# Attention-output flips behind the key or query projection of the second unit

**Profiler page.** The page is one execution under the profiler, slowest core; times in us unless marked ns, Lnnn a source line. Parts: engine busy times, 40 slices in busy tenths (PEclk is TensorE's granted clock), DMA queues, the critical chain, the costliest instruction groups (busy, mean ns, idle before and its releaser), DMA issues.

```text
span 4232.7 us, 82106 instructions; the slowest of 8 cores (4223.3 to 4232.7 us)
## 1 busy us (share of the span) xinstructions
PE 4105.8 (97%) x28322; PEld 2055.4 (49%) x28322; DVE 2441.0 (58%) x5877; ACT 2088.2 (49%) x2782; POOL 282.3 (7%) x198
## 2 busy tenths in 40 slices
PE   5999999999998799999999999999999999999998
PEld 2555555555554344444444444444444444444444
DVE  3666666666655556555555555555555555655554
ACT  2777677677665244444444444444444444444443
POOL 2011211222211000000000000000000000000000
PEclk9999999999998899999999999999999999999999
DMA  9555555555531500000000000000000000000000
GB/s 209 158 152 159 164 163 158 160 157 166 161 100 54 140 16 16 23 16 23 16 16 23 16 23 16 23 16 16 23 16 23 16 20 19 16 23 16 23 11 21
DMA packets 117086, 273.75 MB, mean 65 GB/s; under 512 B 10188, under 2 KB 51148, under 8 KB 116688
## 3 DMA queue, kind: packets, MB, share of 16 engines
q1 hardware_dynamic: 108368, 260.10, 20.2%
q0 software_dynamic: 8320, 8.39, 1.4%
HBM read 213.93 MB, written 62.91 MB: 65 GB/s over the span
## 4 chain that ended last, share of the span: by engine, by line
PE 95%; DVE 2%; issue 1%; ACT 1%; POOL 1%; DMA 0%; DVEq 0%; POOLq 0%; ACTq 0%; SPq 0%
PE PA L868 21%; PE W L309 11%; PE PC L839 10%; PE PE L848 10%; PE PF L848 10%; PE PD L839 10%; PE W L337 6%; PE W L325 5%; PE PB L819 3%; PE S L195 2%; PE AV L224 2%; PE W L233 2%; PE W L272 1%; PE AV L220 1%; PE W L255 0%
## 5 line engine op out<-in xcount | busy, mean ns | idle before, releaser
L868 PE MATMUL PA<-wd_sb,hqT 128*128 128x512 fp8e4 x4096 | 967.4, 379 | 3.0 <-ACT d_sb L1021 1.8
L868 PEld LDWEIGHTS PA<-wd_sb,hqT 128*128 128x128 bf16 x4096 | 379.3, 98 | 366.0 <-issue 3.3
L1042 ACT ACTIVATE hqT<-PB,cm 128x512 bf16<-128x512 f32 x512 | 350.0, 684 | 385.0 <-PE PB L819 385.0
L1030 ACT ACTIVATE gs_sb<-PD,czero,statsC 128x512 bf16<-128x512 f32 x256 | 199.7, 780 | 652.8 <-PE PD L839 648.6
L839 PE MATMUL PC<-wg_sb,xqT 128*128 128x512 fp8e4 x2048 | 485.5, 380 | 2.5 <-ACT xqT L1000 2.5
L1030 ACT ACTIVATE gs_sb<-PC,czero,statsC 128x512 bf16<-128x512 f32 x256 | 199.6, 780 | 581.3 <-PE PC L839 581.3
L848 PE MATMUL PF<-wu_sb,xqT 128*128 128x512 fp8e4 x2048 | 483.8, 379 | 0.5 <-DVE Hb L975 0.5
L848 PE MATMUL PE<-wu_sb,xqT 128*128 128x512 fp8e4 x2048 | 484.1, 379 | 0.0
L839 PE MATMUL PD<-wg_sb,xqT 128*128 128x512 fp8e4 x2048 | 483.8, 379 | 0.0
L975 DVE SCALAR_TENSOR_TENSOR Hb<-gs_sb,statsC,PF 128x512 bf16<-128x512 bf16 x256 | 190.4, 744 | 492.9 <-PE PF L848 492.9
L975 DVE SCALAR_TENSOR_TENSOR Hb<-gs_sb,statsC,PE 128x512 bf16<-128x512 bf16 x256 | 191.2, 747 | 421.8 <-PE PE L848 402.6
(11 more groups left out here) (145 smaller groups left out, 4746.9 us busy)
## 6 DMA issues: line engine op xcount, KB each, us to landing
xt<-x SPq DMA_DIRECT2D x64, 512.0 KB, 6.8
wld<-wg SPq DMA_DIRECT2D x64, 512.0 KB, 4.4
xr<-x SPq DMA_DIRECT2D x64, 512.0 KB, 7.5
wld<-wu SPq DMA_DIRECT2D x64, 512.0 KB, 4.6
wld<-wd SPq DMA_DIRECT2D x64, 512.0 KB, 4.3
y<-out_sb SPq DMA_DIRECT2D x64, 512.0 KB, 2.9
x1t<-x1d SPq DMA_DIRECT2D x64, 256.0 KB, 3.3
x1d<-x1s SPq DMA_DIRECT2D x60, 256.0 KB, 5.0
```

Source lines behind the costliest of these rows:

```text
L868: mm = t_.matmul(ps["PA"][:, 512 * hf:512 * (hf + 1)], h.hqT[c % 4][:, 128 * j:128 * (j + 1)], h.wd_sb[:, H * ic + 512 * hf:H * ic + 512 * ...
L1030: s_.activation(h.gs_sb[b % 2][:], h.gate_ps[b % 2], AF.Silu, scale=h.statsC[t % 4][:, 17:18], bias=h.czero[:]).then_inc(sem["silu"], 1)
L1042: s_.activation(h.hqT[c % 4][:], ps["PB"][:, 512 * (u % 2):512 * (u % 2) + 512], AF.Identity, bias=h.cm1536[:]).then_inc(sem["flip_e"], 1)
```

**Starting point.**

- time, median of 3 runs: 4233.71 us (4233.26 to 4234.67)
- time of the profiled execution: 4234.2 us
- its span on the slowest core: 4232.7 us (cores: 4223.3 to 4232.7)
- TensorE matmuls (PE) busy: 4105.8 us (97%)
- VectorE (DVE) busy: 2441.0 us (58%)
- ScalarE (ACT) busy: 2088.2 us (49%)
- 700 to 1000 us of the span: PE busy 294.98 of 300 us, DVE 190.42, ACT 211.59

**Computes.**

```python
def attn(x, Wq, Wk, Wv, Wo):
    q, k, v = (proj(Wq), proj(Wk), proj(Wv))
    scores = jnp.einsum('bnsd,bntd->bnst', q, k) * scale
    scores = jnp.where(mask[None, None], scores, -jnp.inf)
    attn = jax.nn.softmax(scores, axis=-1)
    out = jnp.einsum('bnst,bntd->bnsd', attn, v)
    out = out.transpose(0, 2, 1, 3).reshape(B, S, H)
    return jnp.einsum('bsh,oh->bso', out, Wo)

def ffn(x, w_gate, w_up, w_down):
    gate = jax.nn.silu(_bitlinear(x, w_gate))
    return _bitlinear(gate * _bitlinear(x, w_up), w_down)

x = x + _layernorm(attn(_layernorm(x), Wq, Wk, Wv, Wo))
x = x + _layernorm(ffn(_layernorm(x), w_gate, w_up, w_down))
```

**Change tried.** In unit 1 TensorE makes the key or query projection first and the two flips of AO behind it, ahead of the attention-times-values product; the order in which banks are taken follows. VectorE copies the flips to `AOT` behind its normalising of the output projection and the mask of the unit, instead of ahead of both.

```diff
@@ Plan.unit
-        if u == 1 and is_tile(T - 1):
-            self.take("o", T - 1, 0)
-            self.take("o", T - 1, 1)
         if u == 2 and is_tile(T):
             self.take("q0s", T)
...
         if is_tile(p):
             self.take("qk", p // 4, 4 * (p % 4) + u)
+        if u == 1 and is_tile(T - 1):
+            self.take("o", T - 1, 0)
+            self.take("o", T - 1, 1)
         if u < 2 and is_tile(p):
             self.take("v", p, u)
@@ tensor_a
-            if u == 1 and is_tile(T - 1):
-                t_.wait_ge(sem["normed"], 4 * T)
-                for g in range(2):
-                    flip(("o", T - 1, g), h.AO[:, 512 * g:512 * (g + 1)])
             if u == 2 and is_tile(T):
                 mini_scores(T)
...
                 mm.then_inc(sem["fill"], 1)
+            if u == 1 and is_tile(T - 1):
+                t_.wait_ge(sem["normed"], 4 * T)
+                for g in range(2):
+                    flip(("o", T - 1, g), h.AO[:, 512 * g:512 * (g + 1)])
             if u > 0 and is_tile(T):
                 values(T, u - 1)
@@ vector_a
             if u == 1:
-                if is_tile(T - 1):
-                    for g in range(2):
-                        ps, empty = filled(("o", T - 1, g))
-                        v.tensor_copy(h.AOT[:, 512 * g:512 * (g + 1)],
-                                      ps[:]).then_inc(empty, 1)
                 if is_tile(T - 2):
                     norm_o(T - 2, 128, h.pj[T % 2], h.statsB[T % 2])
...
             if is_tile(T):
                 mask(T, u)
+            if u == 1 and is_tile(T - 1):
+                for g in range(2):
+                    ps, empty = filled(("o", T - 1, g))
+                    v.tensor_copy(h.AOT[:, 512 * g:512 * (g + 1)], ps[:]).then_inc(empty, 1)
             if u == 3 and is_tile(T):
                 mini_sum(T)
```

**Effect.** The kernel now needs 0.76% more time.

The changed kernel takes 4265.96 us (median of 5 runs) against 4234.65 us for the kernel before on the same chip: a ratio of 1.0076, 95% interval 1.0062 to 1.009. It is slower by about 31 us. The forecast was 4233 us within 4224 to 4242.

The account below looks back on a forecast made before the run. The prediction took TensorE to bound the attention stage, where the change acts. Minus 9 us for the flips' wait and plus 9 us for the new bank wait summed to no change: 4233 us, range 4224 to 4242.

Parts of the forecast that it names:

- VectorE's two copies move behind the mask, where it has idle time: about 0: On VectorE in the attention stage: the AOT copies move behind the mask into idle time, costing about 0.
- the flips' wait for AO: On TensorE, mostly at turns between sequences: 10.7 us of waiting, shown 13 times; a projection ahead covers 9 us of it.
- the new bank wait for ScalarE: Values projection waits for ScalarE's eviction of the projection: 0.1 to 0.28 us later, say 0.17, over 52 tiles 9 us.
- The two terms of TensorE: On TensorE: 9 us gained from the flips' AO wait against 9 us lost to the values projection's bank wait; no change.

**Why the prediction was wrong.**

**The main cause.** The changed kernel is about 31 us slower because VectorE's mask in unit 1, a multiply of the exponentials by the mask, now starts while GpSimd runs its residual add (the normalised output projection `pj` plus the input), and is held up until the add is over: 2.05 us instead of 0.68 in an ordinary tile, and over 1 us 47 times up to 1250 us. Behind it on VectorE stand the two copies of the flips to `AOT` and the copy of the values projection to `Vt`, which empties the bank that TensorE's next key or query projection wants. With the add alone held back until the mask was done, the changed kernel took 4226.03 us instead of 4265.96. The collision is worth 40 us, and without it the change is faster than the kernel before, by about 8 us (ratio 0.9981, interval 0.9971 to 0.9991).

**Where the 40 us stand in the profile.** 36 of them are seen as waits. TensorE waited 30.5 us for the copy to `Vt` up to 1250 us, and 0.3 us with the add held back. In the last tiles, which have no projections, the attention-times-values product waited longer for `AO` (us in total, times, longest; first before, then after):

```profile
PE AV L220 <- DVE AO L425: 8.7, 7, 1.6
```
```profile
PE AV L220 <- DVE AO L425: 13.9, 6, 3.3
```

With the add held back this wait was 8.1 us.

**The step that failed: "VectorE's two copies move behind the mask, where it has idle time: about 0".** That term was put at 0 and measures 40 us. The forecast counted VectorE's durations as fixed and asked only whether they fit. It did not ask what else the move sets free. The copies had been a buffer: behind them the normalising of `pj`, which releases GpSimd's add, came late and the mask directly after it, so in nearly every tile the mask was running when the add began. Taken away, the normalising ran at once, the add came earlier than the mask, and the mask fell into it. The trace of the kernel before already held the warning, in its last tiles (timeline):

```profile
1323.78 2.37 POOL L767 TENSOR_TENSOR x1s<-xr,pj 128x1024 bf16<-128x1024 f32 x1 [12.74 <-DVE pj L402]
...
1324.85 1.85 DVE L416 TENSOR_TENSOR A<-A,mask 128x1024 bf16<-128x1024 bf16 x1
```

A mask of this width otherwise takes 0.68 us. This one took 1.85 and ended 0.55 us behind the end of the add. Five masks over 1 us (1.20 to 1.85 us) stand there before the change, each begun while an add ran.

**Right: the flips' wait for AO disappears.** Before, the flips waited 10.7 us up to 1250 us for the last normalised output; the forecast let a projection ahead of them cover 9 us of it. After the change none of this wait is left there.

**Too high: the new bank wait for ScalarE, put at 9 us in sum.** With the change the values projection takes the bank that ScalarE empties of the projection just made. The dependence is real: in an ordinary tile ScalarE's eviction ends at 881.75 and the values projection starts at 881.90, 0.33 us behind the start of the last attention-times-values product in front of it (0.09 before; medians over the tiles up to 1250 us). But the way from the scores to that product is 0.21 us shorter, since the flips no longer stand right behind the scores, waiting for AO. From the start of the scores to the start of the values projection the tile takes 3.35 us after (878.55 to 881.90) and 3.31 before (860.48 to 863.79), with medians over the tiles of 3.35 and 3.32. So the loss is 0.04 us instead of the 0.17 forecast, about 2 us over 52 tiles, an estimate. ScalarE's eviction starts 0.09 us before the instruction ahead of it is shown to end, and the release took 0.15 us, not up to 0.27.

**The sum without the collision.** The two terms of TensorE, 9 us gained and 9 us lost, were said to cancel. By these readings they do not: 10.7 us are saved and about 2 lost, which is near the 8 us measured with the add held back.

**Right but for the collision: copies behind the mask cost nothing.** With TensorE's part of the change alone, where VectorE still copied to `AOT` ahead of the mask but behind the later flips, the kernel took 4237.73 us: VectorE emptied the bank about 0.2 us late in most tiles (8.2 us in 42 waits). With the copies behind the mask and no collision it was in time (4226.03 us). So the VectorE half of the change was right in itself; what spoiled it was the normalising that it let go first. With the normalising of `pj` put behind the mask, the changed kernel took 4229.26 us, 3 us more than with the add held back: TensorE waited 1.8 us longer for the copy to `Vt` (2.1 us up to 1250 us) and, in the last tiles, 1.4 us longer for `AO` (9.5 us).

**Why the collision alone is harmless.** In the kernel before, with nothing changed but the normalising put ahead of the copies, the mask was long too (1.77 us) and ended as late, 4.30 us behind the start of the scores, as in the changed kernel. The kernel took 4234.66 us, ratio 1.0001. VectorE still had 0.43 us of idle time ahead of the copy to `Vt`, and started it 5.32 us behind the scores, as in the kernel before; the changed kernel started it at 6.04 us (medians over the tiles up to 1250 us). It takes both: the add let go before the mask, and work that others wait for behind the mask.

**What to carry to other kernels.**

When an instruction moves within an engine's queue, look at what stood behind it and now runs earlier, and at what that releases on other engines. Then lay the released work beside the instructions that run at that time: a duration read from the trace holds only for the neighbours that it had there. Before trusting a median duration, look at the minimum and maximum of the group; a few outliers in a corner of the trace (up to 1.85 us among 0.68) can be the rule after the move.

**What the runs showed of the hardware.**

VectorE's mask has both inputs in SBUF (a bf16 multiply of two tensors), and so has GpSimd's add. In the changed kernel's trace 52 masks that are 1024 wide began 0.27 to 0.79 us behind the start of an add. Each ended 0.54 to 0.56 us behind the end of the add, however early it had begun, and the profile books the blocked time as busy time of the mask. In the trace of the kernel before, 55 such masks began first: they took their 0.68 us, and the add was the longer one, 2.37 to 2.45 us instead of 2.13. Seven masks that are 512 wide began first as well, and there the add took its 2.13 us.

The Trainium skill, page "SBUF — State Buffer", section "Who interferes with whom", states that a VectorE instruction with two SBUF inputs contends with a GpSimd instruction that reads SBUF, that the pair of ports which the two engines share is an exclusive lock, and that issue order decides who blocks. The trace agrees, in both orders of mask and add; that it is the ports no run here shows by itself.

The block is not quite the whole instruction. The mask alone takes 0.68 us and ends 0.55 us behind the add; a 512 wide mask takes 0.42 us and ends 0.28 us behind it. The add that began with 0.39 us of the mask left was longer by 0.25 us, and one that began with 0.13 us left was not longer. From these durations an estimate: about the first 0.13 us of the blocked instruction run beside the end of the other.

Copies from PSUM did not mind: the two AOT copies took 1.28 us beside the add (63 pairs with the add held back) and 1.29 us without it (64 pairs in the kernel before). That agrees with the same section of the Trainium skill, by which an instruction with at most one SBUF input outside the two-port modes does not contend.
